# A state-space and attention kernel: a held buffer write, GpSimd's share of the C products, moved gathers and more keep-busy matmuls

**Trace summary.** How to read it: one execution, slowest core, us unless ns; L and a number is a source line. 1 busy time by engine, 2 the same in 40 slices (tenths; PEclk the granted TensorE clock), 3 DMA queues, 4 the chain that set the end, 5 groups by cost and what they waited for, 6 DMA issues and landing times. The chain is left out here.

```text
span 541.8 us, 8781 instructions; the slowest of 8 cores (533.7 to 541.8 us)
## 1 busy us (share of the span) xinstructions
PE 478.8 (88%) x3322; PEld 221.7 (41%) x3322; DVE 423.9 (78%) x424; ACT 296.0 (55%) x561; POOL 339.1 (63%) x223
## 2 busy tenths in 40 slices
PE   5988799989988888899878886997899899998996
PEld 4342122222222212354112221431567777877784
DVE  2577999999999999999999999999444465534641
ACT  1587776675475663745666433443255257651463
POOL 4552999779958999999959999899100070000400
PEclk9999999999999999999989999999999999997899
DMA  5605976864686786799647558792240000000000
GB/s 148 159 17 139 212 161 130 195 152 120 168 206 153 192 198 155 175 199 247 160 112 186 136 155 203 191 226 72 82 164 0 1 2 3 1 1 0 2 3 15
DMA packets 22186, 65.59 MB, mean 121 GB/s; under 512 B 5072, under 2 KB 7184, under 8 KB 21888
## 3 DMA queue, kind: packets, MB, share of 16 engines
q1 hardware_dynamic: 21120, 63.38, 47.4%
q0 software_dynamic: 768, 1.57, 1.5%
q10 hardware_dynamic: 256, 0.08, 0.1%
HBM read 63.51 MB, written 1.51 MB: 120 GB/s over the span
## 5 line engine op out<-in xcount | busy, mean ns | idle before, releaser
L1061 POOL TENSOR_TENSOR m_dBx<-m_dtx,m_brep 128x1024 f32<-128x1024 f32 x95 | 222.1, 2360 | 39.8 <-DVE m_hst L1200 20.8
L825 ACT ACTIVATE m_dA<-m_dt,m_aneg 128x512 f32<-128x512 f32 x180 | 119.1, 684 | 121.0 <-DVE m_hst L1204 92.0
L1204 DVE TENSOR_TENSOR_SCAN m_hst<-m_dA,m_dBx 128x1024 f32<-128x1024 f32 x60 | 136.9, 2281 | 2.1 <-ACT m_dA L825 1.5
L564 PE MATMUL m_acc<-m_hst,ident 64*64 64x512 f32 (+1 forms) x768 | 123.2, 601 | 4.9 <-POOL m_hst L1048 1.9
L506 PE MATMUL m_crep<-m_bcs,m_pickf 64*64 64x512 f32 x696 | 94.4, 614 | 34.8 <-DVE m_hst L1180 34.6
L1180 DVE TENSOR_TENSOR m_hst<-m_hst,m_crep 128x1024 f32<-128x1024 f32 x86 | 102.8, 1196 | 0.9 <-PE m_crep L506 0.7
L1746 POOL COPY t_xw<-t_xnp 97x100 f32<-97x100 f32 (+2 forms) x66 | 15.9, 298 | 101.3 <-DVE t_xnp L1872 101.3
L564 PEld LDWEIGHTS m_acc<-m_hst,ident 64*64 64x64 f32 (+1 forms) x768 | 33.1, 134 | 82.3 <-issue 65.7
L506 PEld LDWEIGHTS m_crep<-m_bcs,m_pickf 64*64 64x64 f32 x696 | 18.3, 130 | 100.9 <-DVE m_hst L1180 85.6
L1211 DVE TENSOR_TENSOR_SCAN m_hst<-m_dA,m_hst,m_dBx 128x512 f32<-128x512 f32 x30 | 38.5, 1283 | 1.1
L1207 DVE TENSOR_TENSOR_SCAN m_hst<-m_dA,m_dBx 128x512 f32<-128x512 f32 x30 | 36.4, 1214 | 0.9 <-POOL m_dBx L1061 0.9
(11 more groups left out here) (266 smaller groups left out, 710.3 us busy)
## 6 DMA issues: line engine op xcount, KB each, us to landing
m_brep<-bc SPq DMA_DIRECT2D x190, 256.0 KB
m_crow<-bc SPq DMA_DIRECT2D x20, 256.0 KB, 5.7
t_table<-in_table SPq DMA_DIRECT2D x1, 1526.0 KB, 7.9
t_table<-in_table SPq DMA_DIRECT2D x1, 1045.5 KB, 10.5
feat<-m_fe SPq DMA_DIRECT2D x4, 192.0 KB, 5.4
m_hst<-in_w_in SPq DMA_DIRECT2D x1, 672.0 KB
m_cw<-in_convw SPq DMA_DIRECT2D x1, 672.0 KB, 8.3
m_wout<-in_wout SPq DMA_DIRECT2D x1, 576.0 KB, 9.3
```

What stands on the lines that cost most here:

```text
L564: mm = pe.matmul(half(acc, b)[LO * h:LO * h + LO], ident[rows, own], half(hst[rows, g % H_RING, :], h), start=s == 0, stop=s == NS - 1)
L825: nc.scalar.activation(dA_half(q), half(dt[:, i % DT_RING, :], h), ACT.Exp, scale=aneg[:, t, j, s:s + 1]).then_inc(dA_done, 1)
L1061: pool.tensor_tensor(dBx[:, g % B_RING, :], dtx[:, i % DTX_RING, :], brep[:, g % R_RING, :], ALU.mult).then_inc(dBx_done, 1)
L1204: dve.tensor_tensor_scan(out, dA[:, a:a + L], inp, 0.0, ALU.mult, ALU.add).then_inc(scan_done, 1)
```

**Old kernel.**

| what | us |
|---|---|
| median of the runs | 544.84 |
| the profiled execution's own time | 543.63 |
| its longest span (core 2) | 541.8 |
| spans of cores 0 to 7 | 538.8, 537.0, 541.8, 541.2, 540.2, 536.3, 534.5, 533.7 |
| busy on core 2: TensorE, VectorE, GpSimd, ScalarE | 478.8, 423.9, 339.1, 296.0 |
| mean of one scan of 1024 with dA in PSUM (60 of them) | 2.281 |
| mean of one scan with dAx in SBUF (6 of them) | 2.551 |
| one product on GpSimd | 2.36 |

**Task.**

```python
# stage 0: four directions br, 192 inner channels, 16 states each
dt = softplus(dbl[..., :12] @ dtw.T + dtb)
def step(s, inp):
    xt, dtt, bt, ct = inp
    dA = jnp.exp(dtt[:, :, None] * A)
    s = s * dA + (dtt * xt)[:, :, None] * bt[:, None, :]
    return s, jnp.einsum('bds,bs->bd', s, ct)
...
x = x + x0 * sigmoid((row + col + diag + anti) / 4)    # x0 = gn(x)
x = x + full_attention(gn(x))                          # 1024 tokens
x = x + neighbourhood_attention(gn(x), kernels 3,5,7)  # "local layer" 0
x = x + neighbourhood_attention(gn(x), kernels 3,5,7)  # "local layer" 1
```

**Patch.** The product dBx of step 67 joins HELD: it waits for the end of the scan of step 65. GpSimd takes nine C products in place of ten, at other steps; the one left out falls to VectorE. The eight indirect gathers of BACK_AT are issued beside steps 70, 72 and 79 to 84 in place of 69 to 72 and 79 to 82. In the local layers eleven keep-busy matmuls are added and three taken out: three ahead of the last group_sums of layer 0 and three behind it, two ahead of the first scores of layer 1, three ahead of its third scores, and five in place of eight ahead of the first group_turned of layer 1.

```diff
-WARM_GROUP = [{7: 2, **{g: 3 for g in range(8, 14)}}, {0: 8, 1: 4, **{g: 2 for g in range(4, 8)}}]
+WARM_GROUP = [{7: 2, **{g: 3 for g in range(8, 14)}}, {0: 5, 1: 4, **{g: 2 for g in range(4, 8)}}]
...
-FEAT_AT, BACK_AT = {58 + 2 * n: n for n in range(KT // 2)}, {g: kt for kt, g in enumerate([69, 70, 71, 72, 79, 80, 81, 82])}
+FEAT_AT, BACK_AT = {58 + 2 * n: n for n in range(KT // 2)}, {g: kt for kt, g in enumerate([70, 72, 79, 80, 81, 82, 83, 84])}
...
-HELD = [AHEAD[n] + B_RING - 1 for n in (0, 2, 4)]
+HELD = [*[AHEAD[n] + B_RING - 1 for n in (0, 2, 4)], AHEAD[4] + 2]
...
-POOL_C = [34, 37, 49, 58, 61, 83, 87, 90, 93, 94]
+POOL_C = [35, 37, 48, 58, 62, 84, 88, 91, 94]
...
+                if not WOVEN[layer]:
+                    keep_warm(2, ps_s[:, 0, 0:HALF])
                 group_scores(0)
                 group_scores(1)
                 late(0)
                 group_values(0)
                 late(1)
+                if not WOVEN[layer]:
+                    keep_warm(3)
                 group_scores(2)
...
+                if layer < LAYERS - 1:
+                    keep_warm(3, ps_v)
                 group_sums(len(groups) - 1)
+                if layer < LAYERS - 1:
+                    keep_warm(3, ps_v)
```

**Estimate beforehand.** VectorE's order of scans and products up to 377 us and TensorE's order in the local layers were taken as bounds: 544.84 - 2.5 (scan stage) - 2.3 (local layers) = 540.0 us, between 535.5 and 543.3; faster by over 0.2%: 0.87.

**After the run.** The kernel now needs 0.83% more time.

The changed kernel takes 546.46 us in the median of 20 runs (544.09 to 550.77), beside 543.24 us for the kernel before in 20 runs. The ratio is 1.0083, with a 95% interval of 1.0061 to 1.0105: slower by 0.8%, outside the range that was given.

A forecast was written before the change was run, and what follows sets the result against it.

The forecast's parts named there:

- VectorE ends near 377.5 and one addition is left: End of the scans: with only step 94 on GpSimd, one 1.0 us addition remains, stage ends near 378.5 instead of 381.0.
- The cost of one more product on VectorE, 1.1 us: Loop of scans: the tenth C product returns from GpSimd to VectorE and costs 1.1 us there.
- The held scan gains 1.6 us: Scan of step 65: with step 67's product held behind it, about 2.3 us in place of 3.90, 1.6 gained.
- the 2.3 us: Local layers: added matmuls fill TensorE's gaps and end clock drops; 2.3 us taken because one core that still drops sets the time.
- some 0.5 us of overrun: Local layers: the new matmuls overrun TensorE's gaps of 0.6 and 0.4 us by some 0.5 us at full clock.
- The strongest way to the other side: Six gathers in a row exhaust GpSimd's lead, VectorE waits about 3 us, drops stay with 0.5 of extra matmuls: 546 us.

**Why the prediction was wrong.**

The main cause of the 0.8% is the new list of C products on GpSimd (a C product multiplies the scanned state of a step by its C row): nine in place of ten, at other steps. With the ten old places alone put back, and everything else as changed, the kernel took 542.16 us, ratio 0.9949 (0.9914 to 0.9983) to the kernel before; with the nine new ones the ratio is 1.0083 (1.0061 to 1.0105). The new list costs about 1.3%, or 7.3 us, by these ratios and 4.3 us by the medians (546.46 against 542.16). The fastest core, which the clock disturbs least, went from 532.6 to 539.9 us in the median, and the traces show 7.5 us in the state-space stage (340.4 against 332.9 us from the first scan to the statistics, on the fastest cores): 3.2 us at the end of the stage, 1.1 us for the product that VectorE took over, and about 3 us in four waits of VectorE for ScalarE, which leaves 0.2 us without a cause. Two changes each took back half in the traces: with step 93's product returned to GpSimd the stage took 336.7 us, and with nine products at other places and no such waits 336.6.

**"VectorE ends near 377.5 and one addition is left": this step failed, and it is 3.2 of the 7.5 us.** The forecast let the product of step 93 go from GpSimd to VectorE at 1.1 us and expected the end of the stage to gain, since the last additions had waited for GpSimd. It looked at who released the additions, on one core, and not at the whole order of TensorE. On that core GpSimd was late; it had waited 3.62 us for a load, against 0.4 to 1.5 us on the others:

```profile
353.50 4.66 POOL L1061 TENSOR_TENSOR m_dBx<-m_dtx,m_brep 128x1024 f32<-128x1024 f32 x2 [3.62 <-DMA m_brep<-bc]
```

On the other seven the last additions ended 1.15 us behind VectorE's last product before the change, so there was nothing to gain. And the change brought a loss. The replicated C has one buffer, m_crep. Once step 93 is VectorE's, TensorE may write C for step 95 only when VectorE has multiplied by C of 93; in its order it also does the addition of 93 first, a full-width one of 1.94 us. So C of 95 came 1.8 us after its scan had ended, and a matmul group of 1.1 us and two additions of 2.96 us came behind it. While GpSimd has step 93, C of 95 is written before its scan ends, and the additions of 93, 94 and 95 come in one block of 3.1 us. From the start of the last scan to the statistics it took 12.0 us before (13.8 on the core that the forecast read) and 15.2 us with the change. With step 93 alone given back to GpSimd it took 12.0 us again, and the kernel had a ratio of 0.9970 (0.9933 to 1.0006).

**The cost of one more product on VectorE, 1.1 us, was right.** The 80th to the 95th scan took 51.6 us, and 50.5 with step 93 given back.

**Left out: VectorE's waits for ScalarE.** Where GpSimd has a C product, VectorE does two scans without a product between them, and the decay factors of the second must come within that time. ScalarE writes them as halves into a ring of three in PSUM. If the first of the two scans is split in halves, its first half sets a buffer free early and nothing waits. If it is a whole scan, a half of the second can only be written when it ends: 0.69 us of exponential and the signals make 0.86 us. Here are VectorE and then ScalarE of the changed kernel, core 1, at step 90, behind the product of 88:

```profile
356.61 2.28 DVE L1204 TENSOR_TENSOR_SCAN m_hst<-m_dA,m_dBx 128x1024 f32<-128x1024 f32 x1
...
359.75 2.29 DVE L1204 TENSOR_TENSOR_SCAN m_hst<-m_dA,m_dBx 128x1024 f32<-128x1024 f32 x1 [0.86 <-ACT m_dA L825]
...
358.93 1.30 ACT L825 ACTIVATE m_dA<-m_dt,m_aneg 128x512 f32<-128x512 f32 x2 [2.87 <-DVE m_hst L1204]
```

And the kernel before, same core, behind the product of 87, where the first scan is a split one:

```profile
354.86 1.22 DVE L1207 TENSOR_TENSOR_SCAN m_hst<-m_dA,m_dBx 128x512 f32<-128x512 f32 x1
356.11 1.28 DVE L1211 TENSOR_TENSOR_SCAN m_hst<-m_dA,m_hst,m_dBx 128x512 f32<-128x512 f32 x1
357.31 2.26 DVE L1204 TENSOR_TENSOR_SCAN m_hst<-m_dA,m_dBx 128x1024 f32<-128x1024 f32 x1
...
356.10 0.69 ACT L825 ACTIVATE m_dA<-m_dt,m_aneg 128x512 f32<-128x512 f32 x1 [1.46 <-DVE m_hst L1207]
```

ScalarE starts at 356.10, at the end of the first half, and the next scan follows at once. The change put four products (35, 62, 88, 91) ahead of two whole scans; 34, 61, 87 and 90 had stood ahead of a split one. Each of the four waits is 0.86 us; the first of them replaces one of 0.45 us two steps later. With nine products at places ahead of split scans all four were gone, and the kernel had a ratio of 0.9978 (0.9942 to 1.0015), though the late end (14.4 us) stayed.

**"The held scan gains 1.6 us": the mechanism was right, its worth was that of the kernel before.** The scan of step 65 took 3.90 us on core 2 and 4.96 on core 1 before, 2.28 with the change. In both cases it ended 2.15 us behind the end of GpSimd's product, as a scan does that does not move until the product is over. By the Trainium skill, "SBUF — State Buffer", section "Who interferes with whom", a VectorE instruction with two SBUF inputs contends with a GpSimd instruction that reads SBUF. The trace agrees, 4.96 us being 2.8 us of waiting and a scan of 2.2. But with the moved C products GpSimd is done with step 67 by 0.4 us into the scan even without the hold: taking only the hold away left the scan at 2.28 to 2.52 us on seven cores and 4.68 on the eighth, the next scan became 0.2 us shorter, and the ratio, 1.0063 (1.0003 to 1.0123), is not to be told from the changed kernel's. With the products in the old places the stretch around it took 7.8 us with the hold, against 9.3 to 11.1 before on seven of eight cores. The hold is no full cure: with nine products at other places the scan took 3.05 to 3.90 us on six cores, behind the product of step 66, which is not held.

**The local layers: the clock held as forecast, but the 2.3 us are not shown.** The forecast was 2.3 us for the end of the drops to 1.2 GHz, with some 0.5 us of overrun. All eight cores held 2.4 GHz there, and from the statistics ahead of the last layer to the end each took 38.2 us where the range had been 37.9 to 43.4. With the added matmuls taken out again the drops came back and the ratio was 1.0133 (1.0085 to 1.0181) in place of 1.0083: 0.5%, about 2.7 us (5.3 us between the medians, of four runs on that side), of which a part may belong to drops elsewhere in that run. With the old C products and everything else changed, the slowest core had a median of 540.4 us where it had 541.4 before, 1.0 us less, while the stage with the scans alone had become 1.8 us shorter on the fastest core. In the profile of that run drops of the clock at 225 to 240 us set the slowest core, so a gain in the local layers could not show.

**A new drop of the clock, not forecast.** Ahead of step 93 TensorE has nothing to do for 2.64 us in the changed kernel, since one C product and one addition were put off. After it the clock fell to 1.2 GHz on all eight cores for a few us, on core 1 from 374 to 378 us. The Trainium skill, "TensorE: Matmul & The Clock Gate", section "What's actually happening", says that the clock's gate is set by how busy the engine has been; by that rule, filling the idle time should keep the clock, and it did: with one replication more and the addition of 91 not put off, it stayed at 2.4 GHz on all cores. What else decides is open: on two of the eight cores without the hold, and on three of the eight without the added matmuls, the same 2.65 us of idle time left the clock at 2.4 GHz. The clock was worth 0.8 us at the end of the stage (14.4 in place of 15.2 us) and nothing that the time shows: 546.87 us, ratio 1.0083.

**The strongest way to the other side was named wrongly.** It was to be GpSimd falling behind through six gathers in a row. The 66th to the 80th scan took 47.8 us against 48.0, and with the old C products and the new gathers the 80th to the 95th took 48.7 against 48.9: moving the gathers cost nothing.

The sum of the differences on the fastest cores from the first scan to the statistics is 0.4 + 1.1 - 1.5 - 0.2 + 2.7 + 3.2 = 5.7 us lost. The medians of the times differ by 3.2 us, and those of the slowest cores' spans by 2.0 (541.4 and 543.4). The slowest core of the kernel before had lost up to 5 us to drops in the local layers that the changed kernel does not have; how much of the difference that is was not separated. Not settled is why some cores, other ones in each run, lose 1.3 to 4.2 us between steps 48 and 64; each of those whose clock was read there had dropped to the lower level at 225 to 240 us. It was seen on one core of the kernel before and one of the changed kernel, on none with the nine products ahead of split scans, and on three to seven cores in the other runs.

**What to carry to other kernels.**

When an instruction goes from one engine to another, follow the buffer that it now shares and write out the in-order list of every engine behind it, and not only the one that released the last wait: here one product of 1.2 us moved three operations behind a single buffer. In a loop with rings of different lengths a place has a phase, and one step's shift of an otherwise equal instruction can open a wait on an engine that seems idle. A wait that was priced in the old order has to be priced again in the new one, and on a kernel of many cores the fastest and the slowest core should be looked at apart, since a gain of one can hide a loss of both.

**What the runs showed of the hardware.**

A scan of VectorE with both inputs in SBUF stood still for as long as GpSimd's products ran, while VectorE's products with one input in PSUM kept 1.2 us beside the same GpSimd instructions. It even waited through a product that began after it. Core 0 of the kernel before, GpSimd, then VectorE:

```profile
267.63 7.02 POOL L1061 TENSOR_TENSOR m_dBx<-m_dtx,m_brep 128x1024 f32<-128x1024 f32 x3
271.16 5.63 DVE L1200 TENSOR_TENSOR_SCAN m_hst<-m_dAx,m_dBx 128x1024 f32<-128x1024 f32 x1
```

Three products in 7.02 us are 2.34 us each, so by this estimate the third began at 272.3, 1.1 us into the scan; the scan ended 2.1 us behind the third, and had waited 3.5 us in all. In the local layers TensorE's clock fell though no single gap was longer than 0.7 us, and on some of the cores only; in the state-space stage it fell on all eight cores behind one gap of 2.64 us, and in two other runs five of sixteen cores had the same gap without a drop. An addition done as eight matmul instructions with 128 rows in took 1.94 us, and one done as eight with 64 rows in 1.09 us.
